# A Mamba and mixture-of-experts kernel: jobs at other steps, half of the transposed dt*u in the next chunk, three buffers of scaled x

### What is the reference?

```python
xn = layernorm(x)
# branch 1: Mamba
h = xn @ fc1_w.T + fc1_b;  xz = h @ in_proj_w.T;  xc, z = split(xz)            # 512 channels each
u = silu(conv4(xc) + conv_b)                                                   # causal, 4 taps
dt_low, Bm, Cm = split(u @ x_proj_w.T)                                         # 16, 16, 16 columns
dt = softplus(dt_low @ dt_proj_w.T + dt_proj_b);  A = -exp(A_log)
state = exp(dt * A) * state + (dt * u) * Bm;  y = sum over 16 states of state * Cm   # in time
out1 = ((y + u * D) * silu(z)) @ out_proj_w.T @ fc2_w.T + fc2_b
# branch 2: 8 experts, the 2 best by a softmax gate
out2 = sum over the two of gate * (xn @ We[e] + be[e])
result = x + out1 + out2
```

### Which lines change?

The tables of steps are new, with the PSUM banks of the jobs. Of the four transposes of dt*u, the two of the second half of the channels move into the chunk that uses them (`DUT_LATE`). `xb` has three buffers, not two; `c_wide` three, not four, and `prod` five, not six. ScalarE takes most results three steps behind their job, not two, and Ln and the steps that follow come seven behind it. ScalarE still makes all four parts of `xb` (`XB_ACT`).

```diff
-PROD_SLOTS = 6
+PROD_SLOTS = 5
+XB_SLOTS, C_SLOTS = 3, 3
+XB_ACT = (0, 1, 2, 3)
 H_SLOTS = 4
 Q_XNT = ((0,), (1,))
-Q_YG = ((2,), (4,), (10,), (11,))
-Q_GT = (10,)
-Q_XC = ((5, 6), (8, 9), (13, 14), (17, 18))
-Q_Z = ((15, 16), (19, 20), (21, 22), (23, 24))
-Q_LOGIT = (25, 26)
-Q_LOGIT_TURN = (35,)
-Q_OUT = ((29, 30), (37, 38), (43, 44), (47, 48))
+Q_YG = ((3,), (6,), (12,), (15,))
+Q_GT = (21,)
+Q_XC = ((5, 6), (14, 15), (16, 17), (21, 22))
+Q_Z = ((7, 8), (10, 11), (19, 20), (24, 25))
+Q_LOGIT = (17, 18)
+Q_LOGIT_TURN = (30,)
+Q_OUT = ((27, 28), (36, 37), (38, 39), (43, 44))
 Q_XD = (31, 32, 33, 34)
-Q_BC = (39,)
-Q_DT = ((40,), (44,), (48,), (52,))
-Q_DUT = ((55,), (57,), (61,), (62,))
-Q_MOE = ((3, 4), (4, 5), (6, 7), (12, 13), (18, 19), (26, 27), (35, 36), (40, 41),
-         (45, 46), (49, 50), (51, 52), (53, 54), (55, 56), (58, 59), (59, 60), (61, 62))
-
-Q_ACC = (38, 6)
-Q_GATE_Y = (3, 5, 12, 13)
-Q_EDGE = (8, 9, 10, 11, 12)
-Q_EDGE_ADD = 22
-Q_SILU = 27
-Q_TOP2 = tuple(range(37, 50))
-Q_E2 = 52
-Q_SHARE = (53, 54, 55, 56, 57, 58)
-Q_STATS = (39, 40, 41, 42)
-Q_AGGR = 47
-Q_NORM = 52
-Q_LOAD_X, Q_STORE_C, Q_LOAD_RES = 6, 38, 53
+Q_BC = (38,)
+Q_DT = ((39,), (41,), (47,), (53,))
+Q_DUT = ((53,), (56,))
+Q_DUT_LATE = ((1,), (10,))
+Q_MOE = ((2, 3), (4, 5), (12, 13), (23, 24), (29, 30), (41, 42), (46, 47), (48, 49), (49, 50), (50, 51), (54, 55), (56, 57), (58, 59), (59, 60), (60, 61), (61, 62))
+
+Q_ACC = (39, 7)
+Q_GATE_Y = (4, 7, 13, 16)
+Q_EDGE = (17, 18, 19, 20, 21)
+Q_EDGE_ADD = 25
+Q_SILU = 29
+Q_TOP2 = tuple(range(32, 45))
+Q_E2 = 48
+Q_SHARE = (50, 51, 52, 53, 54, 55)
+Q_STATS = (24, 25, 26, 27)
+Q_AGGR = 31
+Q_NORM = 32
+Q_LOAD_X, Q_STORE_C, Q_LOAD_RES = 6, 38, 48
...
-BANK = {**numbered(XNT, (0, 1)), (LOGIT, 0): 1, (LOGIT_TURN, 0): 1, **numbered(XC, (2, 3, 1, 3)),
-        (XDBL, 0): 0, (BC, 0): 0, **numbered(DELTA, (1, 0, 1, 0)), **numbered(DUT, (2, 3, 0, 3)),
-        (GT, 0): 1, **numbered(YG, (2, 0, 0, 2)), **numbered(OUT, (2, 2, 2, 2)), **numbered(Z, (2, 1, 2, 0)),
-        **numbered(MOE, (3, 1, 0, 0, 0, 3, 3, 3, 3, 3, 2, 3, 1, 1, 2, 1))}
+BANK = {**numbered(XNT, (0, 2)), (LOGIT, 0): 3, (LOGIT_TURN, 0): 3, **numbered(XC, (2, 0, 2, 3)),
+        (XDBL, 0): 1, (BC, 0): 3, **numbered(DELTA, (1, 3, 1, 3)), **numbered(DUT, (2, 1)), **numbered(DUT_LATE, (1, 0)),
+        (GT, 0): 0, **numbered(YG, (0, 0, 2, 1)), **numbered(OUT, (0, 0, 2, 2)), **numbered(Z, (3, 1, 1, 1)),
+        **numbered(MOE, (3, 1, 3, 2, 2, 0, 0, 2, 3, 0, 0, 2, 0, 1, 2, 3))}
...
-        xb = sb("xb", [P, 2, TB, HD])
+        xb = sb("xb", [P, XB_SLOTS, TB, HD])
...
-        c_wide = sb("c_wide", [P, 4, CT])
+        c_wide = sb("c_wide", [P, C_SLOTS, CT])
...
-            while slots[at % STEPS] != slots[i]:
+            while slots[at % len(slots)] != slots[i]:
...
         X_SLOT = [q % X_BANKS for q in range(STEPS)]
+        XB_SLOT = [m % XB_SLOTS for m in range(UNITS)]
+        C_SLOT = [m % C_SLOTS for m in range(UNITS)]
+        C_LOADS = [16 * C_SLOT.count(slot) for slot in range(C_SLOTS)]
...
-                wait(sp, prod_ready, ck.count(STEPS, HK * (m - 3)))
+                wait(sp, prod_ready, ck.count(STEPS, HK * (unit_before(C_SLOT, m) + 1)))
                 apart(sp, passed)
-                sp.dma_start(c_wide[:, m % 4, :], c_rows[ck.part, n:n + 1, :].to_broadcast((P, CT))).then_inc(c_loaded[m % 4], 16)
+                sp.dma_start(c_wide[:, C_SLOT[m], :], c_rows[ck.part, n:n + 1, :].to_broadcast((P, CT))).then_inc(c_loaded[C_SLOT[m]], 16)
...
-                        m = (q + 5) // 2
+                        m = (q + 3) // 2
                         if m < UNITS and has_steps:
...
                                 clamp(f, k)
-                            if q == Q_DT[k][-1] + 6:
+                            if q == Q_DT[k][-1] + 7:
                                 times_u(f, k)
...
-                    if q == Q_XNT[k][-1] + 1:
+                    if q == Q_XNT[k][-1] + 2:
...
-                if q == Q_LOGIT[-1] + 2:
+                if q == Q_LOGIT[-1] + 3:
...
-                if q == Q_XD[-1] + 2:
+                if q == Q_XD[-1] + 3:
...
-                if q == Q_BC[0] + 2:
+                if q == Q_BC[0] + 3:
...
-                    if q == Q_DT[k][-1] + 2:
+                    if q == Q_DT[k][-1] + 3:
...
-                    if q == Q_DT[k][-1] + 5:
+                    if q == Q_DT[k][-1] + 7:
...
-                for j in range(TB):
-                    if q == min(Q_DUT[j][-1] + 2, STEPS - 1):
-                        half, t = j // 2, 2 * (j % 2)
+                for j in range(2):
+                    if q == Q_DUT[j][-1] + 3:
                         bank = take(f, (DUT, j))
-                        wait(act, xb_ready, f.count(TB * UNITS, (half - 1) * TB * NSTATE))
-                        act.copy(duT[:, t:t + 2, half * HD:(half + 1) * HD], bank[:].rearrange("p (t d) -> p t d", t=2)).then_inc(duT_ready, 1)
+                        wait(act, xb_act, f.count(len(XB_ACT) * UNITS, -len(XB_ACT) * NSTATE))
+                        act.copy(duT[:, 2 * j:2 * j + 2, 0:HD], bank[:].rearrange("p (t d) -> p t d", t=2)).then_inc(duT_ready, 1)
+
+            def take_late(ck, q):
+                for j in range(2):
+                    if q == Q_DUT_LATE[j][-1] + 3:
+                        act.wait_ge(side_filled, side_count(ck, (DUT_LATE, j)))
+
+                        wait(act, xb_act, ck.count(len(XB_ACT) * UNITS))
+                        act.copy(duT[:, 2 * j:2 * j + 2, HD:2 * HD],
+                                 bank_of((DUT_LATE, j))[:].rearrange("p (t d) -> p t d", t=2)).then_inc(duL_ready, 1)
...
-                if n == 0:
-                    act.wait_ge(duT_ready, ck.count(TB, 2 * half + t // 2 + 1))
+                if n == 0 and half == 0:
+                    act.wait_ge(duT_ready, ck.count(2, t // 2 + 1))
                     act.wait_ge(bc_ready, ck.count(1, 1))
-                if t == 0:
-
-                    wait(act, x_filled, ck.count(STEPS, HK * (m - 1)))
-                act.activation(xb[:, m % 2, t, :], duT[:, t, half * HD:(half + 1) * HD], ACT.Identity,
-                               scale=bc[:, ck.part, t, n:n + 1]).then_inc(xb_ready, 1)
+                if n == 0 and half == 1:
+                    act.wait_ge(duL_ready, ck.count(2, t // 2 + 1))
+                if t == XB_ACT[0]:
+
+                    wait(act, x_filled, ck.count(STEPS, HK * (unit_before(XB_SLOT, m) + 1)))
+                act.activation(xb[:, XB_SLOT[m], t, :], duT[:, t, half * HD:(half + 1) * HD], ACT.Identity,
+                               scale=bc[:, ck.part, t, n:n + 1]).then_inc(xb_act, 1)
...
-                    if q == Q_Z[k][-1] + 2:
+                    if q == Q_Z[k][-1] + 3:
...
-                        if m < UNITS:
-                            scale_b(ck, m, 2 * j)
-                            scale_b(ck, m, 2 * j + 1)
+                        for t in XB_ACT[2 * j:2 * j + 2] if m < UNITS else ():
+                            scale_b(ck, m, t)
...
                         gate_z(ck, q)
+                        take_late(ck, q)
...
-                    if has_back and q == Q_GT[0] + 2:
+                    if has_back and q == Q_GT[0] + 3:
...
-                    at = Q_XC[k][-1] + 3
-                    if q == at and early:
+                    at = Q_XC[k][-1] + 2
+                    if q == at and not early:
                         tap(f, k, 0)
-                    if q == at and not early:
-                        tap(f, k, 1)
-                    if q == at + 1 and early:
-                        tap(f, k, 2)
+                    if q == at + 1:
+                        tap(f, k, 1 if early else 2)
...
-                    if q == Q_XNT[k][-1] + 2:
+                    if q == Q_XNT[k][-1] + 3:
...
-                    if q == Q_DT[k][-1] + 6:
+                    if q == Q_DT[k][-1] + 7:
...
+
+            def turn_du(of, bank, half, pair):
+
+                pe.wait_ge(du_ready, of.count(DT, HK * (half + 1)))
+                for t, kk in product(range(2), range(HK)):
+                    at, rows = t * HD + kk * P, slice((2 * pair + t) * P, (2 * pair + t + 1) * P)
+                    last = pe.transpose(bank[:, at:at + P], wide[:, half * HK + kk, rows], ident[:])
+                return last
...
-                    half, t0 = k // 2, 2 * (k % 2)
-                    pe.wait_ge(du_ready, f.count(DT, HK * (half + 1)))
-                    for t, kk in product(range(2), range(HK)):
-                        at = t * HD + kk * P
-                        last = pe.transpose(bank[:, at:at + P], wide[:, half * HK + kk, (t0 + t) * P:(t0 + t + 1) * P], ident[:])
+                    last = turn_du(f, bank, 0, k)
...
+                elif kind == DUT_LATE:
+                    last = turn_du(ck, bank, 1, k)
...
-                    pe.wait_ge(xb_ready, ck.count(TB * UNITS, TB * (m + 1)))
+                    pe.wait_ge(xb_act, ck.count(len(XB_ACT) * UNITS, len(XB_ACT) * (m + 1)))
...
```

(67 more changed lines are left out.)

### What did one profiled run look like?

One profiled execution on the slowest core, in us unless ns is written; L12 is line 12 of the kernel. 1 busy time (PEld: TensorE's weight loads), 2 busy tenths in 40 slices (PEclk: granted clock), 3 DMA queues, 4 the chain that ended last, 5 costly groups with the idle time before them and its releaser, 6 DMA issues.

```text
span 4406.4 us, 90889 instructions
## 1 busy us (share of the span) xinstructions
PE 3850.2 (87%) x24616; PEld 3199.7 (73%) x24616; DVE 3629.3 (82%) x4936; ACT 3714.6 (84%) x7321; POOL 3215.3 (73%) x3418
## 2 busy tenths in 40 slices
PE   4888988888888889888888889898888898888988
PEld 2677777777777777777777777777777777777777
DVE  2888978888888888887888788897888888888986
ACT  2988888888888888888988889888888888888886
POOL 1777877777777777776777677787777777777876
PEclk7999999999999999999999999999999999999999
DMA  2222222222222222222222222222222222222222
GB/s 65 73 73 79 79 77 72 74 76 79 76 75 76 71 79 77 79 73 69 80 79 76 71 79 76 76 79 78 70 77 74 79 76 73 78 73 77 74 75 63
DMA packets 210658, 331.00 MB, mean 75 GB/s; under 512 B 25449, under 2 KB 78194, under 8 KB 210082
## 3 DMA queue, kind: packets, MB, share of 16 engines
q1 hardware_dynamic: 210082, 324.37, 23.7%
HBM read 306.46 MB, written 17.83 MB: 74 GB/s over the span
## 4 chain that ended last, share of the span: by engine, by line
PE 49%; issue 17%; ACT 16%; DVE 12%; POOL 4%; DVEq 1%; ACTq 0%; SPq 0%; POOLq 0%; DMA 0%
PE ps_j L1073 22%; PE ps_x L1184 14%; PE ps_a L1195 10%; ACT xb L796 6%; DVE h L1015 6%; ACT dA L819 3%; POOL prod L673 2%; DVE u L941 2%; ACT sz L832 1%; DVE acc L1003 1%; ACT L728 1%; ACT L757 1%; PE ps_j L1140 1%; POOL wide L658 1%; ACT sz L828 1%
## 5 line engine op out<-in xcount | busy, mean ns | idle before, releaser
L673 POOL TENSOR_TENSOR prod<-h,c_wide 128x512 f32<-128x512 f32 x2048 | 2616.4, 1285 | 925.3 <-DVE h L1015 865.6
L1015 DVE TENSOR_TENSOR_SCAN h<-dA,state,ps_x 128x512 f32<-128x512 f32 x2048 | 2586.7, 1272 | 642.7 <-PE ps_x L1184 329.3
L796 ACT ACTIVATE xb<-duT,bc 128x256 f32<-128x256 f32 x4096 | 1843.6, 499 | 262.1 <-PE ps_x L1184 259.7
L1184 PE MATMUL ps_x<-ident,xb 128*128 128x128 f32 x8192 | 1300.3, 283 | 396.0 <-ACT xb L796 303.5
L1184 PEld LDWEIGHTS ps_x<-ident,xb 128*128 128x128 f32 x8192 | 1014.1, 145 | 802.8 <-issue 425.0
L819 ACT ACTIVATE dA<-dt,A 128x512 f32<-128x512 f32 x2048 | 1461.8, 714 | 22.7 <-DVE h L1015 21.5
L1195 PE MATMUL ps_a<-ident,prod 128*128 128x128 f32 x8192 | 1253.0, 280 | 0.7 <-POOL prod L673 0.5
L1073 PE MATMUL ps_j<-w_exp,xnT 128*128 128x512 f32 x3072 | 974.2, 428 | 64.4 <-DVE acc L1003 40.4
L1195 PEld LDWEIGHTS ps_a<-ident,prod 128*128 128x128 f32 x8192 | 994.7, 145 | 1.2 <-POOL prod L673 0.7
L1073 PEld LDWEIGHTS ps_j<-w_exp,xnT 128*128 128x128 f32 x3072 | 538.3, 196 | 158.6 <-DVE acc L1003 48.0
L1003 DVE SCALAR_TENSOR_TENSOR acc<-ps_j,gates,acc 128x256 f32<-128x256 f32 x1024 | 472.7, 467 | 32.0 <-PE ps_j L1073 29.3
(11 more groups left out here) (123 smaller groups left out, 2336.0 us busy)
## 6 DMA issues: line engine op xcount, KB each, us to landing
c_wide<-c_rows SPq DMA_DIRECT2D x1024, 256.0 KB, 3.1
xin<-in_L_attn_x_dram SPq DMA_DIRECT2D x32, 512.0 KB, 4.5
acc<-in_L_attn_x_dram SPq DMA_DIRECT2D x32, 512.0 KB, 3.8
out_dram<-acc SPq DMA_DIRECT2D x128, 128.0 KB, 1.7
h<-in_L_attn_in_proj_w_dram SPq DMA_DIRECT2D x1, 1024.0 KB
dt<-in_L_ffn_We_dram SPq DMA_DIRECT2D x1, 1024.0 KB
u<-in_L_ffn_We_dram SPq DMA_DIRECT2D x1, 1024.0 KB
c_rows<-small SPq DMA_DIRECT2D x32, 32.0 KB, 2.4
```

What stands on the lines that cost most here:

```text
L673: pool.tensor_tensor(prod[:, PROD_SLOT[i], :], h[:, m % H_SLOTS, kk, :], c_wide[:, m % 4, :], ALU.mult).then_inc(prod_ready, 1)
L796: act.activation(xb[:, m % 2, t, :], duT[:, t, half * HD:(half + 1) * HD], ACT.Identity, scale=bc[:, ck.part, t, n:n + 1]).then_inc(xb_rea ...
L1015: dve.tensor_tensor_scan(h[:, m % H_SLOTS, kk, :], dA[:, q % DT, :], ps_x[X_SLOT[q]][:], state[:, slot_before(ck), n, k:k + 1], ALU.mult, ...
L1184: last = pe.transpose(ps_x[X_SLOT[q]][:, t * P:(t + 1) * P], xb[:, m % 2, t, kk * P:(kk + 1) * P], ident[:])
```

### How fast was the old version?

| what | value |
|---|---|
| time, median of 3 runs | 4411.32 us (4405.44 to 4411.32) |
| profiled execution: its own time, its span | 4408.36 us, 4406.4 us |
| TensorE busy (matmul) | 3850.2 us, 87% of the span |
| ScalarE busy | 3714.6 us, 84% |
| VectorE busy | 3629.3 us, 82% |
| GpSimd busy | 3215.3 us, 73% |
| mean granted TensorE clock | 0.945 of full speed |
| chain of work that ended last | TensorE 49%, issue 17%, ScalarE 16%, VectorE 12%, GpSimd 4% |

### What happened to the run time?

The edit saved 7.9% of the run time.

The changed kernel takes 4060.4 us (median of 4 runs, 4058.64 to 4064.27) against 4409.63 us beside it (4405.44 to 4411.32): ratio 0.9211, 95% interval 0.9195 to 0.9226, or 349 us less. The prediction, 4270 us with a range of 4170 to 4385, had the direction right and less than half of the size.

What follows compares the result with a forecast made beforehand. The prediction took VectorE's scan to set the pace, with two long waits per chunk on ScalarE's decay. Only the wait from the order was to go: 4411 - 138 = 4273 us; it predicted 4270 us, 4170 to 4385.

Steps and rivals of the forecast that it cites:

- The chain at dt: GpSimd's dt*u waits for the old chunk's fourth output, delaying clamp, Ln and decay; ending this saves 4.46 x 31 = 138 us.
- Ln's move from five to seven steps: ScalarE's Ln placed seven steps behind its job, counted with the earlier fourth output as ending the 3.91 us wait.
- the 258 us that Ln waited before: ScalarE's Ln (job 1, step 49) waits for GpSimd's clamp, 258.2 us in all, put down to the dt*u chain.
- The block of two Silu: VectorE's 4.42 us wait per chunk on ScalarE's decay, behind two Silu, was to stay; no gain counted.
- The third buffer of xb: Removes much of ScalarE's 259.7 us of waiting for TensorE, mostly where ScalarE is ahead; counted as nothing.
- The shorter rings of products and of C: Five product slots and three of C were to cost little; no time counted.
- The other side: New places open two in-order waits of 4.42 us per chunk, 274 us against 138, about 4547 us; chance of slower 0.11.

### Why was the prediction right about one wait and wrong about the other?

**The main cause.** VectorE's scan sets the pace, and the kernel before lost its time in waits of the scan at two places of every chunk, both made by the order of the queues: at the block of two Silu on ScalarE, and at the step where dt is made. The new tables of steps, with the third buffer of xb, shrink the first from 12.5 to 3.1 us per chunk and, around the second, take the scan's idle time in steps 48 to 63 from 5.5 to 0.1 us. New waits at other steps take some 3.7 us back, so that the idle time fell from 20.5 to 9.3 us per chunk, and the chunk from 134.7 to 123.5 us. Two edits in the old order show how much each place held: with dt*u of job 0 put behind the output product that it waited for, the old kernel took 79 us less; with TensorE kept busy by useless work while ScalarE makes its two Silu, 87 us less; with both, 4211.8 us against 4408.7, which is 197 of the 349 us.

**The chain at dt: right, mis-sized.** The prediction said that GpSimd's dt*u waits for the old chunk's last output product, that the next clamp stands behind it, Ln behind the clamp and the decay behind Ln, and that the new order ends this, for 138 us. In the changed kernel the wait is gone (4.28 us of VectorE's idle time per chunk to none). But that edit alone, in the old order, gave 79 us: two waits behind it, on Ln's next clamps and on the transposes of dt*u, grew. In the changed kernel these cost nothing either: steps 48 to 63 went from 37.83 to 31.62 us, 6.2 us per chunk or 199 us. The prediction also named Ln's move from five to seven steps as part of the cause. It is not: with Ln put back to five steps the changed kernel took 4057.7 us against 4060.4, although ScalarE then waited 124.5 us for the clamp again. Nor did all of the 258 us that Ln waited before belong to this chain: the figure is for four jobs, and in the trace about 180 us of it stand at job 1, behind the dt*u in question.

**The block of two Silu: wrong.** The step that failed reads "It stays: one step number changes, and the work is the same." The work is the same, 6.32 us on ScalarE before and after. The wait is not the work: it is roughly the work less what the others have in hand when it starts, that is, scans whose decay is made but which have not ended. Before, 1.58 scans were in hand, after, 4.00, the most that four decay buffers allow. VectorE's idle time around the block fell from 12.5 to 3.1 us per chunk. These runs price its parts:

- With the lead cut back to two scans the changed kernel takes 61 us more, with none 181 us more; the wait at the block is then 3.75 and 6.91 us, not 1.91.
- The third buffer of xb carries one of these scans: with two buffers the changed kernel has 3.00 and takes 51 us more. The prediction counted nothing for it. With the old steps the three changed buffer numbers do nothing (ratio 0.9998), so together they pay only with the new steps, which with two buffers of xb already hold 3.00 scans against 1.58.
- Behind the block the kernel before had a second, longer wait that the prediction took no account of. TensorE stood still for 5.21 us, its granted clock fell from 2.4 to 1.2 GHz (0.66 in the mean of the next 15 us), and the scan waited 6.8 us more, nearly all for transposes. With useless transposes put into that gap the clock stayed at 1.00, the old kernel took 87 us less, and 4.2 us of this wait were left. In the changed kernel TensorE's gap is 1.04 us, and the clock stays up there. The longer lead is one reason: cut to two scans and to none, it leaves gaps of 2.77 and 4.93 us. The new steps themselves are another: with two scans in hand in both, the old steps with the new buffers leave a gap of 3.98 us and 8.3 us of low clock per chunk, the new steps 2.77 and 1.8 us.

The page "TensorE: Matmul & The Clock Gate" of the Trainium skill, section "HAM oscillation — how this bites in real kernels", says that a wait between bursts of matmuls can let the clock drop, so that each next burst starts slow. This trace agrees: before, once in each chunk at the block, and once more at the chain of dt, where TensorE stood still for 3.9 us.

**What was foreseen as small.** The shorter rings of products and of C were to cost little, and no run prices them alone. GpSimd's wait for a free product buffer grew from 40.7 to 184.3 us; what that cost is open. The other side, two new waits of 4.42 us in each chunk, did not come, but a smaller one did: ScalarE waits 111.6 us ahead of copying the sums of y (7.8 us before), because results are taken out of the job banks a step later than they could be. With the earlier takes this wait is 41.6 us and the changed kernel needs 3999.1 us, 61 us less.

**What stays open.** Of the 349 us, 152 are left beyond the two edits in the old order. The trace of the run with both shows where they lie. Around the block the scan still stands idle for 9.9 us per chunk, the block's own 4.4 us among them, where the changed kernel has 3.1; at steps 55 to 63 it is 3.3 us, where the changed kernel has none; against that the changed kernel has 3.4 us more at steps 0 to 15 and 37 to 47. So most of the rest lies at the same two places. The lead of four scans (61 us from two to four) holds an unknown part of it. The move of two transposes of dt*u into the next chunk, and the single moves in the tables, were not tried alone, so which of them made the lead is not shown.

### What carries over to other kernels?

Ahead of a long block on one engine of a pipeline, count what its followers have in hand in the timeline: the wait is roughly the block less that. Steps of the jobs that let the lead grow, with buffers that hold it, buy it back; here neither the old steps with more buffers (nothing) nor the new steps with fewer (51 us lost) gave all. Keep TensorE's own work for such a gap, since what follows an idle TensorE may run at half the clock: filling it with useless transposes alone was worth 87 us here. And look for waits where a queue's head needs a result that another engine makes at a later step of the same order: moving the one job pays at once, but here only 79 of 137 us, as the waits behind it grew.

### What did the runs show of the hardware?

The low clock was long where TensorE's longest gap near the block was long, though not in proportion (means per chunk: gap, then low clock in steps 20 to 43): 5.21 us, 7.4 us before; 4.93 us, 6.4 us in the changed kernel with no lead; 3.98 us, 8.3 us with the old steps and the new buffers; 2.77 us, 1.8 us in the changed kernel with a lead of two; 2.29 us, 0.4 us with its xb at two buffers; 1.07 us, none in the old kernel with the useless transposes. Its price has to be read from the waits of the engine that sets the pace: 87 us for 7.4 us per chunk in the old order, where the scan waited for TensorE step after step behind the block. For the 6.4 us per chunk with no lead no run gives a price; the whole loss there was 181 us, of which the four scans alone would make 163 by the estimate 4 x 1.27 x 32.

A table load on ScalarE took 1.28 us, and in the kernel before the activation behind it began 0.01 us later (start 2036.01 us, next start 2037.30 us). The Trainium skill, page "ScalarE: Activation LUTs", section "What ACT_TABLE_LOAD costs", gives 1283 ns, which agrees, and some 1380 ns more for a drain, which these rows do not show.
